# Columns and PSUM banks of their own for the small levels of a multi-scale scan kernel, with the instruction orders relaid

**Profiler page.** One profiled execution on the slowest core, in us unless ns is written; L12 is line 12 of the kernel. 1 busy time (PEld: TensorE's weight loads), 2 busy tenths in 40 slices (PEclk: granted clock), 3 DMA queues, 4 the chain that ended last, 5 costly groups with the idle time before them and its releaser, 6 DMA issues.

```text
span 828.7 us, 11271 instructions; the slowest of 8 cores (823.0 to 828.7 us)
## 1 busy us (share of the span) xinstructions
PE 722.6 (87%) x4164; PEld 493.1 (59%) x4164; DVE 722.4 (87%) x674; ACT 543.9 (66%) x1099; POOL 1.8 (0%) x5
## 2 busy tenths in 40 slices
PE   1999889997988899998789999999767788788997
PEld 1998745555764455576456655576423457346786
DVE  4654459998899999999999999999999999999723
ACT  5146755757699566777999925666764955485562
POOL 0000000000000000000000000000000000000000
PEclk9999899998799999999999999999976799899999
DMA  8500016217122343116213341431034213510001
GB/s 228 136 1 1 1 54 218 90 47 233 52 78 84 113 146 118 59 47 242 82 51 99 124 187 40 140 134 59 19 100 170 92 59 124 207 59 1 21 20 40
DMA packets 29762, 78.21 MB, mean 94 GB/s; under 512 B 7478, under 2 KB 12926, under 8 KB 29450
## 3 DMA queue, kind: packets, MB, share of 16 engines
q1 hardware_dynamic: 29708, 77.50, 28.1%
HBM read 41.23 MB, written 6.55 MB: 58 GB/s over the span
## 4 chain that ended last, share of the span: by engine, by line
DVE 45%; PE 24%; issue 18%; ACT 6%; DMA 5%; SPq 1%; DVEq 0%; ACTq 0%
DVE hb L1636 19%; DVE hb L1657 10%; PE ps L941 7%; DVE hb L1618 6%; PE ps L919 6%; PE ps L884 4%; DVE ys L1517 3%; DMA b_t<-scr 2%; DMA c_t<-scr 2%; PE ps L897 2%; ACT msk L1213 1%; ACT da L1325 1%; DVE xa L1584 1%; DVE hb L1613 1%; DVE msk L1531 1%
## 5 line engine op out<-in xcount | busy, mean ns | idle before, releaser
L1636 DVE TENSOR_TENSOR_SCAN hb<-da,hb 128x1570 f32<-128x1570 f32 (+2 forms) x88 | 285.6, 3273 | 1.0
L941 PEld LDWEIGHTS ps<-down_k,ys 121*128 121x128 f32 x1152 | 144.4, 199 | 22.3 <-DVE ys L1517 9.3
L941 PE MATMUL ps<-down_k,ys 121*128 121x66 f32 (+2 forms) x1152 | 148.4, 282 | 9.9 <-DVE ys L1517 7.3
L919 PE MATMUL ps<-xt,up_k 123*121 123x256 f32 (+2 forms) x512 | 147.4, 428 | 8.5 <-ACT ys L1239 5.5
L855 PE MATMUL ps<-pad,conv_w 128*128 128x392 f32 x432 | 151.7, 498 | 0.2 <-ACT pad L1219 0.2
L1657 DVE TENSOR_TENSOR hb<-hb,c_t 128x3136 f32<-128x3136 f32 (+1 forms) x47 | 140.3, 2998 | 0.2
L1330 ACT ACTIVATE da<-dx_t,a_neg 128x784 f32<-128x784 f32 x128 | 113.6, 941 | 25.0 <-DVE hb L1636 24.1
L1239 ACT ACTIVATE ys<-ps 121x512 f32<-121x512 f32 x144 | 83.6, 593 | 61.3 <-PE ps L919 40.1
L855 PEld LDWEIGHTS ps<-pad,conv_w 128*128 128x128 f32 x432 | 81.1, 191 | 60.9 <-issue 5.4
L919 PEld LDWEIGHTS ps<-xt,up_k 123*121 123x121 f32 x512 | 82.5, 191 | 53.3 <-ACT ys L1239 25.0
L1618 DVE TENSOR_TENSOR hb<-dx_t,b_t 128x3136 f32<-128x3136 f32 x32 | 108.9, 3417 | 2.6 <-DMA b_t<-scr 2.1
(11 more groups left out here) (185 smaller groups left out, 753.4 us busy)
## 6 DMA issues: line engine op xcount, KB each, us to landing
dx_t<-dx SPq DMA_DIRECT2D x32, 784.0 KB, 5.6
b_t<-scr SPq DMA_DIRECT2D x36, 392.0 KB, 4.2
c_t<-scr SPq DMA_DIRECT2D x36, 392.0 KB, 4.1
dx_t<-dx SPq DMA_DIRECT2D x16, 196.0 KB, 2.6
xa<-in_x SPq DMA_DIRECT2D x6, 392.0 KB, 5.3
xb<-xs SPq DMA_DIRECT2D x3, 784.0 KB, 4.5
out<-xb SPq DMA_DIRECT2D x6, 392.0 KB, 2.4
conv_w<-in_conv_w SPq DMA_DIRECT2D x2, 1152.0 KB, 9.6
```

The source lines that it names most:

```text
L919: mm = nc.tensor.matmul(out[0:KP, at:at + len(tiles) * P], up_k[1 - p][0:KP + 2, 4 * a + b, :], x16[0:KP + 2, pa[0]:pa[-1] + 1:2, pb[0]:pb ...
L941: mm = nc.tensor.matmul(img(ps[:, reg, 0:17 * WW])[:, h + h0:h + h1, w + w0:w + w1], ys[0:KP, y % NY, at + n * P:at + (n + 1) * P], down_k ...
L1636: nc.vector.tensor_tensor_scan(h, a, b, 0.0, ALU.mult, ALU.add).then_inc(scan_done, 1)
```

**Old kernel.**

| | us |
|---|---|
| median of 3 runs (lowest to highest) | 837.01 (833.12 to 839.57) |
| profiled execution | 830.54 |
| its span on the slowest core | 828.7 (all cores 823.0 to 828.7) |
| PE busy in the span | 722.6 (87%) |
| DVE busy | 722.4 (87%) |
| ACT busy | 543.9 (66%) |

**Computes.**

```python
def _ssm(x, xw, dtw, dtb, Al, Dv, g, be):          # x: (batch, 128, L)
    xd = jnp.einsum('bdl,kd->blk', x, xw)
    dts, Bs, Cs = xd[..., :8], xd[..., 8:24], xd[..., 24:]
    delta = softplus(jnp.einsum('blr,dr->bld', dts, dtw) + dtb)
    dA  = jnp.exp(delta[..., None] * -jnp.exp(Al))               # 16 states per channel
    dBx = delta[..., None] * Bs[:, :, None, :] * xt[..., None]   # xt: x transposed
    h = h * da + dbx;  y = einsum('bdn,bn->bd', h, c)            # lax.scan over L
    return _layernorm(y + xt * Dv, g, be)

# f1: 28x28, f2: 14x14, f3: 7x7 (stride-2 convolutions of one another)
y3 = _ssm(f3, ...3) + flip(_ssm(flip(f3), ...3))
y2 = _ssm(f2, ...2) + flip(_ssm(flip(f2), ...2)) + up2(y3)
y1 = _ssm(f1, ...1) + flip(_ssm(flip(f1), ...2)) + up2(y2)
out = conv1x1(y1 * silu(z))
```

**Patch.** The two small levels get columns of their own in `dx` (7x7 at column 0, 14x14 behind it), so the eviction of the 14x14 delta no longer waits for the spread copies of the 7x7 one. The narrow results of the slot take one of its two banks each (`NARROW`), and a result waits only for the one that last held its bank; wide results still take both. The four orders are relaid. Among other steps, `v.1@0` and `bc.0@0` move on TensorE ahead of the convolution of sample 1, `bce.0` on ScalarE ahead of `ve.1`, `kron.3` (the products that make the down filter's matrix) and `fold` (the folding of weights) on VectorE into the filter pass of sample 0, and `spill@0` (sample 0's activations to device memory) on the queue ahead of `cl.2`, `cl.1` and `bl.2`.

```diff
+NARROW = {("f2",): 0, ("f3",): 1, ("v", 0): 0, ("bc", 0): 1, ("v", 1): 0, ("bc", 1): 1,
+          ("cen", 0): 0, ("var", 0): 1, ("cen", 1): 0, ("var", 1): 1}
...
 SP_ORDER = """
-load.1@1 load.0@1 sx.0.2@0 bcw.0@0 bl.0@0 sx.1.3@0 cl.0@0 bcw.1@0 bl.1@0 sx.2.2@0 bcw.2@0 sx.2.3@0 sx.2.1@0 cl.1@0
-bl.3@0 cl.2@0 sx.2.0@0 bl.2@0 bl.4@0 cl.3@0 bl.6@0 spill@0 load.0@2 cl.4@0 bl.5@0 load.1@2 cl.5@0 bl.7@0 sx.3.1@0
+load.1@1 load.0@1 sx.0.2@0 bcw.0@0 bl.0@0 cl.0@0 sx.1.3@0 bcw.1@0 bl.1@0 sx.2.2@0 bcw.2@0 spill@0 cl.2@0 cl.1@0
+sx.2.0@0 bl.2@0 sx.2.1@0 sx.2.3@0 cl.3@0 bl.3@0 bl.5@0 load.0@2 cl.4@0 bl.4@0 bl.6@0 cl.5@0 load.1@2 sx.3.3@0 sx.3.2@0
...
 PE_ORDER = """
-down.1.1.8@0 gm2.0.1@1 gm1.3.1@0 gm2.3.1@0 f1@0 f2@0 f3@0 v.0@0 conv.0.0@1 yi.0@0 v.1@0 conv.0.1@1 bc.0@0 conv.0.2@1
+down.1.1.7@0 down.1.1.8@0 gm1.3.1@0 gm2.3.1@0 f1@0 f2@0 f3@0 v.0@0 v.1@0 bc.0@0 conv.0.0@1 bc.1@0 conv.0.1@1
...
 ACT_ORDER = """
-gn.3.1@0 relu.0@1 gn.0.1@1 f1e@0 f2e@0 dist.1@1 f3e@0 ve.0@0 ve.1@0 relu.1@1 bce.0@0 da.0@0 bce.1@0 ve.2@0 da.1.0@0
+ga.3.1@0 gn.3.1@0 relu.0@1 dist.1@1 f1e@0 f2e@0 f3e@0 ve.0@0 bce.0@0 ve.1@0 relu.1@1 da.0@0 bce.1@0 ve.2@0 da.1.0@0
...
 DVE_ORDER = """
-mr.1.1@1 ms.1@1 mc.1@1 mb.1@1 md.1@1 mx.1@1 sp4.0@0 sp4.1@0 kron.3@0 db.0@0 sc.0.0@0 sc.1.0@0 hc.0@0 hc.1@0 sp4.2@0
+cap.1.0.0@0 cap.1.0.1@0 kron.2@0 cap.1.0.2@0 cap.1.0.3@0 cap.1.0.4@0 cap.1.0.5@0 fold@0 kron.3@0 cap.1.0.6@0
+mx.0@1 mr.0.1@1 mr.1.1@1 ms.1@1 mc.1@1 mb.1@1 md.1@1 mx.1@1 sp4.0@0 sp4.1@0 db.0@0 sc.0.0@0 sc.1.0@0 hc.0@0 hc.1@0
...
+        def home(kind, *a):
+            return (NARROW[(kind, *a)],) if (kind, *a) in NARROW else (0, 1)
+        def spot(kind, *a):
+            return slot[:, home(kind, *a)[0]:2, :]
+        SLOT_BEFORE, last_in = {}, [None, None]
+        for (kind, s, a), i in SLOT.items():
+            SLOT_BEFORE[(kind, s, a)] = sorted({last_in[b] for b in home(kind, *a) if last_in[b] is not None})
+            for b in home(kind, *a):
+                last_in[b] = i
...
-        def d_part(n):
-            return dx[:, 0:n]
-        def x_part(n):
-            return dx[:, n:2 * n]
+        PLACE = [0, 2 * LEN[2], 0, 0]
+        PLACE_BEFORE = [[(-1, 3)], [(-1, 3)], [(0, 0), (0, 1)], [(0, 2)]]
+        def d_part(q, n):
+            return dx[:, PLACE[q]:PLACE[q] + n]
+        def x_part(q, n):
+            return dx[:, PLACE[q] + n:PLACE[q] + 2 * n]
...
                 def take(kind, s, *a):
-                    i = SLOT[(kind, s, a)]
-                    if i:
-                        pe.wait_ge(*slot_free[i - 1])
-                    return slot
+                    for i in SLOT_BEFORE[(kind, s, a)]:
+                        pe.wait_ge(*slot_free[i])
+                    return spot(kind, *a)
...
                 def ve_of(s, q):
-                    if i:
-                        b, before = divmod(i - 1, 4)
-                        for j in tiles_of(before):
-                            act.wait_ge(dx_in[j], 16 * tile_full(b, before, j))
-                    nc.scalar.activation(wide(d_part(n), n), wide_ps(slot, n), ACT.Softplus, bias=dt_b[:, w:w + 1]).then_inc(v_act, 1)
+                    for back, before in PLACE_BEFORE[q]:
+                        if s + back >= 0:
+                            for j in tiles_of(before):
+                                act.wait_ge(dx_in[j], 16 * tile_full(s + back, before, j))
+                    nc.scalar.activation(wide(d_part(q, n), n), wide_ps(spot("v", q), n), ACT.Softplus, bias=dt_b[:, w:w + 1]).then_inc(v_act, 1)
```

**Predicted.** The prediction took VectorE as the limit of the middle, busy 642.4 of 660 us. From 837.0 us it took 3.5 for sample 0's start and 1 for later samples: 832.5, rounded to 833 us, range 824 to 842.

**After the run.** New time over old: 0.9936, so faster.

The changed kernel takes 829.89 us (median), the kernel before 836.09 us in the same comparison: ratio 0.9936, with a 95% interval of 0.991 to 0.9961, so about 5.3 us less. The metric is the slowest of 8 cores. In some executions of every kernel the cores of a die show a lower granted clock and take some per cent longer: the medians here are over all executions, ratios and mean spans over the others alone.

A forecast was written before the change was run, and what follows sets the result against it.

The forecast's parts named there:

- Step one: Middle, sample 0's first filter pass to shortly before the last: VectorE busy 642.4 of 660 us; at most 17.6 us returnable.
- Step two: Start of sample 0's scans: decay factors some 3.5 us earlier, at about 116, first product near 119; 3.5 us off the time.
- Step three: The relaid orders: counted as zero, with some spread.
- Step four: Store of sample 0's activations ahead of C, B, delta rows: VectorE waits 6.0 and 5.8 us, 845.3 us; over 1% slower 0.18.
- 1 us on the rest: Later samples, where VectorE hides the chain that starts the scans: perhaps 1 us less.

**Why the prediction held its time and missed its reason.**

**The main cause.** Nearly all of the gain comes from one moved step of the queue: the store of sample 0's activations to device memory. In the kernel before it was issued at 181.85 us, right ahead of the load that reuses its buffer. That load must wait until the store has landed, 6.03 us later, and all that stands behind it in the one queue waits too, among it the B row for one of VectorE's next products. The change issues the store some 50 us earlier (133.10), so that it has long landed when the load comes. This one step, added to the columns and banks with every other order as before, took the kernel from a ratio of 0.9971 (0.9949 to 0.9992) to 0.9901 (0.9879 to 0.9924), 3.8 us of mean core span. Taken back out of the changed kernel it costs 3.5 us (823.5 to 827.0, with a standard error of 0.9 on the difference), nearly all of what the change gains (827.2 to 823.5). The Trainium skill (Perfetto Trace Analysis, section DMA Instruction — HWDGE (DVE, Sync)) puts the semaphore wait of such a copy in the issuing sequencer, which takes the next instruction only after it. The trace agrees: the queue issued nothing between the store at 180.09 us and the load at 186.02 in the kernel with the store in its old place.

**Step one, the middle is bounded by VectorE: right.** VectorE had 642.4 us of work in 660 before and 640.8 after. Its work over the whole span is the same, 722.1 and 721.9 us in the mean of 8 cores, so what was won is its idle time.

**Step two, the start of sample 0 becomes 3.5 us earlier: right as a time of day, wrong as a gain.** With columns and banks of their own and the relaid order, the first product of delta, B and x started at 118.9 us on the slowest core in place of 122.5, and the decay factors started at 116.02 us, right at the landing of the copy (116.00), as drawn. The failed step is that those microseconds "come back" at the end. The next product needs the delta of the 28x28 level, and its matmul stands on TensorE behind convolutions of the next sample until 124.9 us, 1.5 us later than before. At the third product the lead was 1.4 us (152.1 against 153.5). With the start put back in the old order it was still 1.2 (152.3), and with columns and banks alone 1.4 (152.1). With the start relaid alone beside the columns and banks the ratio to the kernel before was 0.9986 (0.9963 to 1.0009), no better than with columns and banks without any new order (0.9971). So the start's order is worth nothing that these runs can tell: 1.0 us slower in mean span beside the old orders, 0.7 us faster beside the new, with errors near half a microsecond.

Read off the profiles alone, the start would look like the whole gain of 2.7 us that the profiled executions show: in the mean of 8 cores the first product is 2.9 us earlier, the stretch from there to the first product of sample 3 is 1.5 us longer, and the rest 1.3 us shorter. Only the kernel with the start put back tells otherwise: its first product comes at 121.1 us, and its sample 1 starts at 280.8 all the same, against 280.7 in the changed kernel and 285.5 before. The columns and banks alone give about 1.2 us of mean span (827.2 to 826.0).

**Step three, the relaid orders count as zero: wrong.** They held the largest term, the store, 3.5 to 3.8 us, and a loss. The changed kernel (823.5) is 1.3 us of mean span slower than columns, banks and moved store with all other orders as before (822.2, 825.79 us median): between the first product of sample 1 and that of sample 3 VectorE idles 5.4 us in the changed kernel and 0.7 in that one. In the profiles the changed kernel is 2.9 us behind that one at the first product of sample 3 and wins back 1.5 us after it. By mean span, one step after the other, the terms are 1.2 for columns and banks, 3.8 for the store and -1.3 for the other orders, 3.7 us in all.

**Step four, the slower side: the right rows with the wrong sign.** The prediction named the moved store as the risk, because it goes ahead of large rows of C, B and delta, and priced it by the rows of the kernel before: 6.03 us for the store, 5.77 us for a late B row. Those rows showed what the store cost in its old place, and VectorE stood only 2.1 us for that B row (mean of 8 cores). In the new one it is issued at 132.9 us while VectorE is at four scans that take 13.65 us from 131.6 (core 0), and the third product was at 152.1 us, earlier than the 153.5 before. The prediction did not ask what the rows themselves were waiting for.

**Why 833 was still near.** That was luck: 3.5 us put on the start and 1 us on the rest stand where about 1 us (columns and banks) and 3.8 us (the store), less 1.3 us, belong, and the two sums, 4.5 and 3.7 us, happen to lie near each other. The measured median is 829.89 us.

**What stays open.** Which of the other relaid steps make the new waits of samples 1 and 2, and why the slowest core lies 4.5 us above the mean in place of 5.6 (1.9 with columns, banks and the moved store alone), was not tried. Nor was the store moved without the columns and banks, so that its 3.8 us are shown beside them only.

**What to carry to other kernels.**

In a queue that issues in order, look for a copy that waits for the landing of the copy just ahead of it: here the queue stood for 6 us, and everything behind was late. Move the first of the pair earlier, into a stretch where the bounding engine has work. A lead won at the start of a pipeline is a gain only if the next product needs nothing that another engine still holds back, so follow it for two or three steps before counting it; and when a row of the kernel before prices a moved step, ask first whether that row is a cost that the move brings or one that it takes away.

**What the runs showed that was not expected.**

- With the relaid orders, columns shared by the small levels again cost far more than at sample 0, where the third product stayed at 152.5 us: at sample 1 the eviction of the 14x14 delta waited 9.44 us for a copy that stood behind a store and a read in the queue. Columns and banks together are worth 1.2 us of mean span with the orders of before; the columns alone, with one eviction moved that could not stand where it was without them, are worth 19.1 us with the new ones (842.7 against 823.5).
- With columns, banks and the moved store, and all other orders as before, the spans of the cores lie much closer together: standard deviation 1.25 us over all cores and compared executions, 3.2 in the kernel before and 3.1 in the changed one. This kernel is also faster than the changed one.
